# Projection of four groups moved behind the next group's probability transposes, and the query product split at four groups

## The diff under test

`project(0)` to `project(3)` move from the end of their own group's turn to behind `probs_T` of the next group; `project(4)` and `project(5)` stay. The query product is computed over the first four groups (444 columns) and then over the last 148 columns, in halves p = 0 and p = 1: the first half of the 444 columns stands directly behind `project(5)`, the second behind the hidden transposes of group 4. ScalarE's copies of it and VectorE's `hn_lo` are cut and ordered to match.

```diff
--- before.py
+++ after.py
@@ -52,6 +52,7 @@
 GATED = 16
 EXP_AT = 18
 SPLITS = 4
+EARLY_Q = 4 * ROWS
 FIRST = TT // ROUND
 SPLIT_E = EX // 2
 SPLIT_FROM = 2
@@ -529,17 +530,22 @@
                 if gi + 2 < NG:
                     exponentials(gi + 2)
 
+            def early_queries(p):
+
+                act.wait_ge(pe_q, p + 1)
+                nc.scalar.copy(qT[:, p, 0:EARLY_Q], ps[:, 2 + p, 0:EARLY_Q]).then_inc(qT_ready, 1)
+
+            act.wait_ge(s_zero, 2)
+            early_queries(0)
             hn_copy(NG - 2)
-            act.wait_ge(s_zero, 2)
-            for p in range(2):
-                act.wait_ge(pe_q, p + 1)
-                nc.scalar.copy(qT[:, p, 0:BANK], ps[:, 2 + p, :]).then_inc(qT_ready, 1)
+            early_queries(1)
             hn_copy(NG - 1)
 
             for p in range(2):
                 act.wait_ge(pe_q, p + 3)
+                nc.scalar.copy(qT[:, p, EARLY_Q:BANK], ps[:, p, 0:BANK - EARLY_Q]).then_inc(qT_ready, 1)
                 nc.scalar.copy(qT[:, p, BANK:TP].rearrange("p (q t) -> p q t", q=Q)[:, :, 0:valid(TILES - 1)],
-                               ps[:, p, 0:T - BANK].rearrange("p (q t) -> p q t", q=Q)).then_inc(qT_ready, 1)
+                               ps[:, p, BANK - EARLY_Q:T - EARLY_Q].rearrange("p (q t) -> p q t", q=Q)).then_inc(qT_ready, 1)
 
 
             e = 0
@@ -722,15 +728,18 @@
                 if gi >= 2:
                     hidden_norm(gi - 2)
                 hidden(gi - 1)
-            hidden_norm(NG - 2)
-            hidden(NG - 1)
-            hidden_norm(NG - 1)
-            for groups in (range(NG - 1), range(NG - 1, NG)):
-                dve.wait_ge(hnT_ready, 2 * (groups.stop))
+            def hidden_rest(groups):
+
+                dve.wait_ge(hnT_ready, 2 * groups.stop)
                 cols = slice(groups.start * ROWS, min(T, groups.stop * ROWS))
                 chain(nc.vector.tensor_tensor(hn_lo[:, :, cols], hnT[:, :, cols], hn_hi[:, :, cols].bitcast(F32),
                                               ALU.subtract), hn_lo_ready)
 
+            hidden_norm(NG - 2)
+            hidden(NG - 1)
+            hidden_rest(range(NG - 2))
+            hidden_norm(NG - 1)
+            hidden_rest(range(NG - 2, NG))
 
             def by_pairs(row):
 
@@ -1096,29 +1105,33 @@
             pe.wait_ge(v_act, B // 2)
             pe.wait_ge(ld_wo, 16)
 
-            def queries(a):
-                cols = (slice(0, BANK), slice(BANK, T))[a]
-                for p in range(2):
-                    for k in range(DC):
-                        last = mm(ps[:, 2 + p - 2 * a, 0:cols.stop - cols.start], wqT[:, k, p * 128:(p + 1) * 128],
-                                  hnT[:, k, cols], start=(k == 0), stop=(k == DC - 1))
-                    last.then_inc(pe_q, 1)
+            def queries(a, p):
+                cols = (slice(0, EARLY_Q), slice(EARLY_Q, T))[a]
+                for k in range(DC):
+                    last = mm(ps[:, 2 + p - 2 * a, 0:cols.stop - cols.start], wqT[:, k, p * 128:(p + 1) * 128],
+                              hnT[:, k, cols], start=(k == 0), stop=(k == DC - 1))
+                last.then_inc(pe_q, 1)
 
             for gi in range(NG):
                 probs_T(gi)
+                if 1 <= gi <= NG - 2:
+                    project(gi - 1)
                 if gi >= 2:
                     hidden_T(gi - 2)
                 if gi + 2 < NG:
                     scores(gi + 2)
                 attend(gi)
-                project(gi)
+                if gi >= NG - 2:
+                    project(gi)
+            pe.wait_ge(hnT_ready, 2 * (NG - 2))
+            pe.wait_ge(ld_nat, 16 * 2)
+            queries(0, 0)
             hidden_T(NG - 2)
-            pe.wait_ge(hnT_ready, 2 * (NG - 1))
-            pe.wait_ge(ld_nat, 16 * 2)
-            queries(0)
+            queries(0, 1)
             hidden_T(NG - 1)
             pe.wait_ge(hnT_ready, 2 * NG)
-            queries(1)
+            queries(1, 0)
+            queries(1, 1)
 
             def sims(j):
                 if j >= 1:
@@ -1160,7 +1173,7 @@
                         pe.wait_ge(sil_ready, e - 1 if e < GATED + 3 else e - 2)
                     if e == 1:
 
-                        pe.wait_ge(qT_ready, 4)
+                        pe.wait_ge(qT_ready, 6)
                     for a in range(2):
                         parts = [(half, src, k) for k in range(DC)
                                  for half, src in ((de_hi, hn_hi), (de_hi, hn_lo), (de_lo, hn_hi))]
```

## The computation

```python
h = tok(x, W, b, class_token, pos_emb)              # (16, 37, 256)
# attention
qkv = (layernorm(h) @ w_qkv).reshape(B, S, 3, 16, 16)
q, k = rope(q), rope(k)
attn = softmax(einsum('bhqd,bhkd->bhqk', q, k) * 0.25 + causal)
h = h + einsum('bhqk,bhkd->bhqd', attn, v) @ w_o    # the projection
# feed forward, on hn = layernorm(h)
q = (hn @ w_queries.T).reshape(b, t, 2, 4, 32)      # the query product
sim = einsum('btphn,hkpn->pbthk', q, keys)          # 4 heads, 128 keys, 2 halves
# top 8 of each half, top 8 of their 64 sums: experts of 4096
ew = silu(einsum('btd,bthkd->bthk', hn, down_embed[indices])) * softmax(scores)
h = h + einsum('bthk,bthkd->btd', ew, up_embed[indices]) \
      + silu(hn @ w_gate.T) * (hn @ w_up.T) @ w_down.T
```

## Where the time went without the edit

| | |
|---|---|
| time, median of 3 runs | 256.35 us (251.92 to 257.22) |
| time of the profiled execution | 251.55 us |
| its span | 249.4 us |
| PE busy | 224.9 us, 90% |
| DVE busy | 178.7 us, 72% |
| ACT busy | 74.9 us, 30% |
| POOL busy | 64.6 us, 26% |
| chain that ended last, by engine | PE 49%, DVE 43%, issue 3%, ACT 2% |

### One profiled run, no edit

One profiled execution on the slowest core, in us unless ns is written; L12 is line 12 of the kernel. 1 busy time (PEld: TensorE's weight loads), 2 busy tenths in 40 slices (PEclk: granted clock), 3 DMA queues, 4 the chain that ended last, 5 costly groups with the idle time before them and its releaser, 6 DMA issues.

```text
span 249.4 us, 5690 instructions
## 1 busy us (share of the span) xinstructions
PE 224.9 (90%) x2356; PEld 195.3 (78%) x2356; DVE 178.7 (72%) x467; ACT 74.9 (30%) x137; POOL 64.6 (26%) x78
## 2 busy tenths in 40 slices
PE   0897976688986899999999999989999999999995
PEld 0896654577763599999999999878888898898883
DVE  0938289767886349999899999988999889852000
ACT  3801109243566252423234644730000101111000
POOL 5015129024334885426052540140000000000000
PEclk9999999999999999999999999999999999999999
DMA  7980000040001228152116340300000000000000
GB/s 242 390 284 0 0 0 1 3 171 21 21 27 32 92 54 284 39 176 83 45 51 203 107 148 3 100 1 3 0 24 0 3 24 0 3 21 3 21 0 13
DMA packets 14808, 16.77 MB, mean 67 GB/s; under 512 B 848, under 2 KB 13248, under 8 KB 14784
## 3 DMA queue, kind: packets, MB, share of 16 engines
q1 hardware_dynamic: 13776, 15.44, 19.0%
q10 hardware_dynamic: 1008, 0.99, 1.2%
HBM read 15.22 MB, written 1.21 MB: 66 GB/s over the span
## 4 chain that ended last, share of the span: by engine, by line
PE 49%; DVE 43%; issue 3%; ACT 2%; ACTq 1%; POOL 1%; DVEq 0%
PE ps L1214 20%; DVE topi L772 5%; PE ps L954 4%; DVE top L769 4%; PE ps L1029 3%; PE ps L1237 3%; PE ps L1216 3%; DVE big L638 3%; PE ps L1217 2%; PE ps L1218 2%; DVE pick L809 2%; PE ps L1195 2%; DVE big L917 2%; PE ps L1103 2%; DVE xn L598 2%
## 5 line engine op out<-in xcount | busy, mean ns | idle before, releaser
L1214 PE MATMUL ps<-ue,big 128*128 128x256 f32 (+1 forms) x224 | 51.6, 384 | 0.7 <-DVE big L917 0.7
L1214 PEld LDWEIGHTS ps<-ue,big 128*128 128x128 f32 (+1 forms) x224 | 40.3, 184 | 8.0 <-issue 1.1
L1169 PE MATMUL ps<-hn_hi,de_hi 128*128 128x296 f32 x128 | 38.7, 302 | 0.0
L1169 PE MATMUL ps<-hn_lo,de_hi 128*128 128x296 f32 x128 | 38.4, 300 | 0.0
L1169 PE MATMUL ps<-hn_hi,de_lo 128*128 128x296 f32 x128 | 38.3, 299 | 0.0
L554 ACT ACTIVATE big<-ps 128x592 f32<-128x592 f32 x32 | 21.1, 665 | 39.0 <-PE ps L1169 38.9
L917 DVE TENSOR_TENSOR big<-ps,big 128x1024 f32<-128x1024 f32 (+1 forms) x19 | 22.7, 1197 | 7.1 <-PE ps L1237 5.6
L1169 PEld LDWEIGHTS ps<-hn_hi,de_hi 128*128 128x128 f32 x128 | 24.0, 188 | 1.7 <-issue 1.7
L1169 PEld LDWEIGHTS ps<-hn_hi,de_lo 128*128 128x128 f32 x128 | 24.2, 189 | 0.0
L1169 PEld LDWEIGHTS ps<-hn_lo,de_hi 128*128 128x128 f32 x128 | 24.1, 188 | 0.0
L571 ACT CAST sil_r<-big 128x512 fp32r<-128x512 f32 (+1 forms) x11 | 6.6, 600 | 57.8 <-DVE big L917 57.8
(11 more groups left out here) (142 smaller groups left out, 457.5 us busy)
## 6 DMA issues: line engine op xcount, KB each, us to landing
de<-in_down_t SPq DMA_DIRECT2D x16, 256.0 KB, 2.9
ue<-in_up_e SPq DMA_DIRECT2D x4, 1024.0 KB, 5.7
big<-in_patches SPq DMA_DIRECT2D x6, 296.0 KB, 4.9
big<-in_w_tok ACTq DMA_DIRECT2D x6, 128.0 KB, 5.3
big<-in_w_qkv SPq DMA_DIRECT2D x1, 768.0 KB, 8.4
h_scratch<-big SPq DMA_DIRECT2D x5, 111.0 KB
downT<-in_wdown_t SPq DMA_DIRECT2D x1, 512.0 KB, 8.7
slots<-in_gate_t SPq DMA_DIRECT2D x1, 512.0 KB, 3.9
```

The lines of the kernel that those rows point to most:

```text
L1169: last = mm(ps[:, dense_bank(e) + a, 0:HALF], half[:, (e // 2) % SPLITS, k, own], src[:, k, a * HALF:(a + 1) * HALF], start=(n == 0), stop ...
L1214: last = mm(acc, sil[:, e, own], ue[:, e, :], start=False, stop=(e == EX - 1))
```

## Measured

Change in run time: +1.7%.

The changed kernel took 255.76 us in the median (254.81 to 257.70, 10 runs), and its ratio to the kernel before is 1.0168, 95% interval 1.0121 to 1.0214: about 4 us slower. The interval lies on both sides of 2%, so it stays open whether the change costs more or less than that. The ratio compares with the executions of the kernel before that took about 251.8 us; the median of its ten times, 256.27 us, is as high because six of them lie from 256.2 to 257.6 us, where the last experiment finds the executions in which TensorE's granted clock fell. The profiled execution took 255.06 us, its span is 252.9 us against 249.4, so the traces are 3.5 us apart.

A forecast was written before the change was run, and what follows sets the result against it. TensorE and VectorE were taken to share the bound where the change acts; about 2.4 us of loop delay, less about 1.1 back, left 1.3: 256.35 + 1.3 = 257.6 us, 8 times in 10 between 252.8 and 259.8.

The forecast's parts named there:

- The loop: Attention loop, VectorE add through GpSimd scaling to moved projection: 5.5 us a group, fourth add about 2.4 us later.
- The filled holes: Middle attention groups: projecting behind the next transposes fills TensorE's 0.43 us wait for ScalarE's copy, at most 1.7 us.
- The give-back of the query product: Query product after attention: its earlier start and transposes between its halves give about 1.1 us back in all.
- the rest reaches the end: VectorE's rest and top-8 searches behind the query product start with TensorE, so the remaining 1.3 us reach the end.
- The clock: Query product on TensorE: 444 columns priced at about 3.2 us from 3.70 for 512; no clock fall was mentioned.
- The rival: Attention loop: scaling ready when transposes ask, holes save 1.7 us, early query product 1.7 more: 252.9 us; no separate chance.

The follow-up runs named there:

- the last experiment: Kernel before plus three idle-filling 256-column fp32 products, output overwritten, where TensorE waits at the attention loop's end: 252.26 us median, ratio 1.0012.

## Afterwards

### Why the prediction was right in its loop and missed the clock

The forecast was 1.3 us slower, within 2% of the kernel before. The measured ratio is 1.0168 (1.0121 to 1.0214), about 4 us. The forecast time, 257.6 us, lies near the measured 255.76, but by luck: it was added to a median of 256.35 us that was itself one of the upper times of the kernel before, and in every execution with such a time for which a clock was recorded the clock had fallen.

**The main cause of the measured outcome is twofold, and the traces put numbers on both.** The moved projections close a loop that delays the last scaling of the probabilities by 2.31 us, and behind the idle time on TensorE its granted clock falls to half from 78.9 to 85.7 us, which costs 2.65 us more on the way to the first top-8 search. The split query product gives 1.47 us back: 2.31 - 1.47 + 2.65 = 3.49, against a difference of 3.5 us between the spans (252.9 and 249.4). The last two terms are both taken against one execution in which filler matmuls (products whose output is overwritten) stood in TensorE's waits, so their difference, 1.18 us, is measured on the two kernels themselves and its parts rest on that execution. A second pair supports the size: with the query product split and the projections left in their old place, the executions with and without the fall lay 2.6 us apart (254.0 and 251.5).

- *The loop, right.* The step said that VectorE's add of a projection, the sum of the exponentials behind it, GpSimd's scaling, the transposes and the moved projection form one loop of 5.5 us a group, and that the fourth add and the last scores come about 2.4 us later. The adds of the changed kernel start at 59.05, 64.48, 69.91 and 75.34 us, 5.43 apart; the fourth stood at 73.03 before, 2.31 earlier. With the add put one group later on VectorE, and GpSimd's order to match, the adds stood 4.7 us apart and TensorE's wait for the scaling fell from 5.3 to 0.8 us, though the projections kept their new place; the stretch from the first scaling to the first search was then 33.28 us, against 35.73 with the loop closed and the clock held.
- *The filled holes, right but small.* TensorE's 0.43 us wait for ScalarE's copy went away in the four groups whose projection moved. Once the loop was closed TensorE waited for the scaling in each group instead, so by these rows nothing of it reached the end.
- *The give-back of the query product, a little too low.* Forecast were about 1.1 us. At full clock, with filler matmuls in TensorE's waits, the stretch from the last scaling to the first top-8 search took 13.89 us against 15.36 before: 1.47 us. The 444 columns took 1.76 + 1.67 = 3.43 us there (forecast 3.2), the last 148 columns 1.27 (forecast 1.1). The step also said that the rest reaches the end one for one. There it did not: behind the first search this kernel took 159.78 us, 1.1 more than the kernel before.
- *The clock, the step that failed.* The sum took every matmul at the durations of the trace before, so at full clock: 3.2 us for the 444 columns of the query product, and nothing extra for the last projection. It put the fall of the clock at nothing, without a reason. The last projection took 1.93 us instead of 1.06 and the first half of the 444 columns 3.19 instead of 1.76. With filler matmuls in the waits, and nothing else changed, the clock stayed at 1.00, and the same stretch shrank from 16.54 to 13.89 us; the ratio to the kernel before went from 1.0168 to 1.0072, the median from 255.76 to 253.94 us. So with the clock held the kernel was about 1.8 us slower than before, near the forecast of 1.3.
- *The rival, that the scaling would be ready in time and the kernel end at 252.9 us, did not come about.* TensorE waited for the scaling in each of five groups, up to 1.84 us.

The kernel before had the warning in it: in its trace TensorE was idle 0.2 to 0.6 of each us from 73 to 81 us and still ran at 1.00, but its times spread from 251.9 to 257.2 us. The forecast took this spread for noise. It was a fall of the clock: of 16 executions of the kernel before, nine took 251.4 to 252.2 us at clock 1.00 and seven 256.2 to 257.6 us at 0.98 to 0.987, and with three short filler products in the idle places ten of eleven took 251.4 to 252.9 us, all at 1.00. So how often the clock falls is itself what a change moves:

| kernel | executions with a recorded clock | of them with a fall |
|---|---|---|
| before, run beside the experiments | 35 | 13 |
| only the query product split | 10 | 4 |
| only the projections moved | 4 | 4 |
| the whole change | 12 | 12 |
| the whole change, loop opened by a later add | 10 | 7 |
| the whole change, filler matmuls | 4 | 0 |
| before, filler matmuls | 11 | 0 |

The two rows with filler show that work in the idle places prevents the fall. That it is the loop's waits that turn some falls into a fall every time is argued and not shown: with the loop opened seven of ten still fell, and ten executions are too few to tell that from the four of ten with the projections left in place. Nor does every fall cost the same: five of those seven took at most 0.8 us more than the three without a fall, while in the kernel before, where the 512-column product follows, the two bundles are 5.6 us apart (medians 257.4 and 251.8). Beside the executions of the kernel before that also fell (256.2 to 257.8 us) the changed kernel (254.8 to 257.7 us) is not slower. The profile of before is one execution, here one without the fall.

The Trainium skill, page "TensorE: Matmul & The Clock Gate", section "What's actually happening", says that the gate has only two states, 1.2 and 2.4 GHz, chosen by how busy the array has been; the trace agrees, with 1.00 and 0.50 as the levels of whole stretches. The same section says of a kernel's start that the number of slow matmuls there varies from run to run of the same kernel. The seven and nine executions of the kernel before show such a difference between executions in mid-kernel.

### What to carry to other kernels

Before a consumer is moved behind another engine's product, follow the dependence around once in each engine's program order: the projection moved by one group turned a loop that ran over two groups into one that ran over a single group, and the fixed order on VectorE decided that. Before a change adds waits to a TensorE stage with holes, price the work behind it at half clock too, and when the times of one kernel lie in two bundles, look at the granted clock of each before calling it noise. A few filler matmuls, overwritten later, tell the clock apart from the loop; but look at where every stage then starts and ends, as here they also moved the searches against GpSimd's work and lost 1.1 us of what they won.

### What the runs showed of the hardware that was not expected

By the rows, the time of a small cast on VectorE (128 x 128, uint32 to f16) depends on what GpSimd does at the same time. In the changed kernel its first four instances took 0.23 to 0.64 us; with filler matmuls in TensorE's waits, where the whole stage had moved against GpSimd's work, 0.64 to 1.32. Timeline with the filler:

```profile
96.91 1.28 POOL L423 TENSOR_TENSOR de_lo<-de,de_hi 128x512 fp32r<-128x512 f32 x1
96.95 1.32 DVE L787 CAST topf<-topi 128x128 f16<-128x128 uint32 x1
```

and the changed kernel, where the same cast ran ahead of the subtraction:

```profile
98.13 0.61 POOL L421 CAST de_hi<-de 128x512 fp32r<-128x512 f32 x1
...
98.53 0.29 DVE L787 CAST topf<-topi 128x128 f16<-128x128 uint32 x1
...
98.83 1.49 POOL L423 TENSOR_TENSOR de_lo<-de,de_hi 128x512 fp32r<-128x512 f32 x1
```

With the filler the cast ended with GpSimd's subtraction (98.27 and 98.19 us). From the first search to the fifth search stage that kernel took 137.65 - 92.62 = 45.03 us and the changed one 137.02 - 94.21 = 42.81, 2.2 less, of which 1.1 were made good later: behind the first search they took 159.78 and 158.69 us. All seven traces fall in two kinds. In three the first cast took 1.28 to 1.32 us and the stage behind the first search 159.7 to 159.8 us: with the filler in the changed kernel, with the projections moved alone, and with the loop opened by a later add on VectorE. In the other four they took 0.29 to 0.62 and 158.7 us. With the loop opened the kernel came to its first search 1.56 us sooner after the first scaling than the kernel before (33.28 us and 34.84); this longer stage took 1.08 of it, and the rest was a first scaling that started 0.48 us later, so the two spans are the same, 249.4 us. That it is the overlap that costs was read from the rows, not tried by a run. The Trainium skill, page "GPSIMD Engine Reference", section "1. Specifications", says that GpSimd's SBUF interfaces are shared with VectorE, and that they contend when the VectorE instruction is in a 2-port performance mode or has two SBUF inputs. The rows agree in that the cast took longer beside GpSimd's subtraction; it has one input, and no row shows its mode.
